# Decoder layer on one core: in self attention the keys are kept between the high parts of the queries, and the next element's moments and normalisation come earlier on VectorE

## What was changed

On ScalarE, in each turn that has a next group, `keep_k` (the bias is added to the projected keys, and they go from the bank of `p_work` to SBUF) moves from behind the four high parts of the queries to between the second and the third. On VectorE `moments(b + 1)` moves from behind `mask(0, 1)` to ahead of `maxima(0)` in the turn `g == 1`, and `normalise(b + 1)` from behind `maxima(3)` to ahead of `maxima(0)` in the turn `g == 2`. No instruction is added or taken away.

```diff
@@ ScalarE, in batch() @@
                         keep_max(b, g)
                         if after:
                             keep_q(*next_)
-                            high_q(*next_, 0, 1, 2, 3)
+                            high_q(*next_, 0, 1)
                             keep_k(*next_)
+                            high_q(*next_, 2, 3)
                         exps(0, 1)
                         if some:
                             keep_ka(*prev, at)
@@ VectorE, in batch() @@
                         if some:
                             make_e(*prev, at)
+                        if g == 1 and not last:
+                            moments(b + 1)
+                        if g == 2 and not last:
+                            normalise(b + 1)
                         maxima(0)
                         mask(0, 1)
-                        if g == 1 and not last:
-                            moments(b + 1)
                         maxima(1)
                         if g == 1 and not last:
                             dve.wait_ge(s["ln_stats"], TT * (b + 2))
@@
                         mask(2, 3)
                         maxima(3)
-                        if g == 2 and not last:
-                            normalise(b + 1)
                         maxima(4)
```

## What the kernel has to compute

```python
x = x + self_attn(layernorm(x))          # the change acts here
x = x + cross_attn(layernorm(x), ctx, ctx, mask)
x = x + ffn(layernorm(x))                # silu(x @ wg.T) * (x @ wu.T) @ wd.T

def self_attn(x):                        # q, k projected; v is x itself
    q, k = split(x @ w_attn.T + b_attn)
    y_ar = softmax(causal(q @ k.T / sqrt(32))) @ v
    e = v[1:] - y_ar[:-1]
    k2 = x[:-1] @ w_k2.T + b_k2
    qa = -leaky_relu(-q[1:] / sqrt(32), 0.02)
    ka = sigmoid(k2 / sqrt(32) * 0.02)
    y_ma = causal0(qa @ ka.T) @ e        # linear, no softmax
    return y_ar @ w_proj.T + b_proj + shift(y_ma) @ w_proj.T + b_proj
```

## The kernel as it stood

| What | Value |
|---|---|
| median of three runs | 2915.2 us |
| profiled execution, its time | 2913.42 us |
| its span | 2911.7 us |
| mean granted TensorE clock, share of full | 0.965 |
| TensorE matmul busy | 2648.5 us (91%) |
| VectorE busy | 1853.2 us (64%) |
| ScalarE busy | 1241.8 us (43%) |
| GpSimd busy | 303.1 us (10%) |
| turns of self attention: `turn_max` of the first and of the last | starts at 51.7 and 1124.5 us |

### Profiler output for the unedited kernel

How to read it: one execution, slowest core, us unless ns; L and a number is a source line. 1 busy time by engine, 2 the same in 40 slices (tenths; PEclk the granted TensorE clock), 3 DMA queues, 4 the chain that set the end, 5 groups by cost and what they waited for, 6 DMA issues and landing times. The chain is left out here.

```text
span 2911.7 us, 43072 instructions
## 1 busy us (share of the span) xinstructions
PE 2648.5 (91%) x15344; PEld 1748.3 (60%) x15344; DVE 1853.2 (64%) x2680; ACT 1241.8 (43%) x2216; POOL 303.1 (10%) x465
## 2 busy tenths in 40 slices
PE   7999999999999997588999999999999689999999
PEld 5666666666666665444554555445554278888887
DVE  5776776676766765567777787878777363333332
ACT  4454544444444443245455555555555232222221
POOL 1111112121211111100010100001010000000000
PEclk8999999999999998689999999999999899999999
DMA  3111211111111111311112111111111230000000
GB/s 120 30 48 41 52 42 47 44 45 44 45 44 45 44 30 37 119 44 34 48 48 69 54 47 47 51 44 47 44 51 34 74 114 29 29 33 30 31 33 18
DMA packets 62726, 140.93 MB, mean 48 GB/s; under 512 B 9352, under 2 KB 10376, under 8 KB 57480
## 3 DMA queue, kind: packets, MB, share of 16 engines
q1 hardware_dynamic: 62592, 138.97, 16.1%
HBM read 71.05 MB, written 25.17 MB: 33 GB/s over the span
## 5 line engine op out<-in xcount | busy, mean ns | idle before, releaser
L1805 DVE TENSOR_REDUCE xa_negmax<-xa_p_query 128x1 f32<-128x512 f32 x512 | 343.3, 688 | 181.3 <-PE xa_p_query L1462 175.4
L1647 ACT ACTIVATE xa_prob<-xa_p_key,xa_m_scale 128x512 f32<-128x512 f32 x512 | 337.0, 686 | 192.3 <-PE xa_p_key L1448 185.3
L904 DVE TENSOR_REDUCE sa_negmax<-sa_p_query 128x1 f32<-128x384 f32 (+3 forms) x384 | 226.9, 599 | 221.5 <-PE sa_p_query L487 220.4
L1462 PE MATMUL xa_p_query<-xa_ks,xa_qs 97*128 97x512 f32 x512 | 226.7, 447 | 14.0 <-DVE xa_negmax L1805 10.7
L1448 PE MATMUL xa_p_key<-xa_qs,xa_ks 98*128 98x512 f32 x512 | 210.1, 441 | 31.2 <-ACT xa_prob L1647 27.8
L1462 PEld LDWEIGHTS xa_p_query<-xa_ks,xa_qs 97*128 97x128 f32 x512 | 96.5, 190 | 173.6 <-DVE xa_negmax L1805 130.2
L2236 DVE SCALAR_TENSOR_TENSOR ff_h<-ff_pu,ff_silu 128x512 f32<-128x512 f32 x96 | 66.4, 692 | 209.9 <-ACT ff_silu L2158 209.6
L2158 ACT ACTIVATE ff_silu<-ff_pg 128x512 f32<-128x512 f32 x96 | 57.3, 597 | 293.5 <-PE ff_pu L2108 293.5
L1448 PEld LDWEIGHTS xa_p_key<-xa_qs,xa_ks 98*128 98x128 f32 x512 | 96.9, 196 | 138.2 <-ACT xa_prob L1647 98.4
L1479 PE MATMUL xa_p_out<-xa_prob,xa_v 128*32 128x512 f32 x1024 | 142.7, 630 | 36.1 <-ACT xa_prob L1647 23.1
L479 PE MATMUL sa_p_query<-sa_ks,sa_qs 96*128 96x256 f32 (+2 forms) x512 | 168.1, 372 | 4.0 <-DMA sa_ks<-sa_ks 1.6
(11 more groups left out here) (225 smaller groups left out, 5802.0 us busy)
## 6 DMA issues: line engine op xcount, KB each, us to landing
sa_rows<-in_x SPq DMA_DIRECT2D x8, 1024.0 KB, 6.3
sa_qs<-sa_qs SPq DMA_DIRECT2D x32, 256.0 KB, 2.9
sa_ks<-sa_ks SPq DMA_DIRECT2D x32, 256.0 KB, 2.9
sa_res<-in_x SPq DMA_DIRECT2D x8, 1024.0 KB, 5.5
x<-sa_res SPq DMA_DIRECT2D x32, 256.0 KB, 3.3
xa_rows<-x SPq DMA_DIRECT2D x8, 1024.0 KB, 5.5
xa_v_next<-in_ctx SPq DMA_DIRECT2D x8, 1024.0 KB, 5.4
xa_qs<-xa_qs SPq DMA_DIRECT2D x32, 256.0 KB, 2.9
```

Source lines behind the costliest of these rows:

```text
L904: dve.tensor_reduce(dst, src, AX_X, ALU.max, negate=True).then_inc(s["max_made"], 1)
L1462: pe.matmul(p_query[:, n % 2, :], qs[0:MAX_ROW, slot, h, qt * P:(qt + 1) * P], ks[0:MAX_ROW, slot, h, :], start=True, stop=True).then_inc( ...
L1647: act.activation(prob[:, n % P_RING, :], p_key[:, n % 2, :], ACT.Exp, scale=m_scale[:, 0:1]).then_inc(s["exp_made"], 1)
L1805: dve.tensor_reduce(negmax[:, h, qt:qt + 1], p_query[:, n % 2, :], AX_X, ALU.max, negate=True)\
```

## Measured

Slower: a run takes 1.0% more time than it did.

The kernel with the change takes 2940.5 us (median of 4 runs, 2935.9 to 2946.85), the kernel before 2913.28 us (4 runs); the ratio is 1.0100 with a 95% interval of 1.0079 to 1.0120. It is slower by 1.0%, 27 us. The profiled execution took 2935.9 us, 22.5 us more than that of the kernel before (2913.42 us).

What follows compares the result with a forecast made beforehand. The prediction took TensorE to set self attention's pace, waiting early in each turn on a gapless stretch of ScalarE. It summed 2915 + 12 - 7 to about 2920 us and expected 2921 us, range 2898 to 2948 us.

Steps and rivals of the forecast that it cites:

- The early wait comes back later: TensorE in self attention: the 0.89 us gained ahead of k2 is stood again before GpSimd's cut of the first probabilities.
- strongest way to the other side: Self attention: ScalarE's gap does not arise or slack absorbs it; earlier k2 counts, 31 x 0.5 + 7 us less, about 2893 us.
- ScalarE's new gap: ScalarE before the kept keys: idle some 0.4 us, delaying exponentials, cut and value matmuls; 12 us more in 31 turns.
- The moved normalisation: VectorE, ahead of the first row maxima: TensorE's 1.06 us wait before the transposes goes in 7 elements, 7 us less.
- The moments' move: VectorE, ahead of the first row maxima: no wait of TensorE was seen for the moments, so moving them brings nothing.
- The clock: TensorE's first value matmuls: gathered waits could bring half clock; 20 more turns at about 1.7 us would give 2955 us.
- likeliest case: Whole kernel: 2915 + 12 - 7, about 2920 us, expected 2921 us; within 0.5% has a chance of 0.50.
- The two terms that the sum did count: Self attention: ScalarE's gap, 12 us more in 31 turns, and the normalisation's wait removed, 7 us less in 7 elements.
- the term left out: TensorE's first value matmuls: more turns at half clock, about 1.7 us each, left open on top of the sum.

## Afterwards

### Why the prediction was right on the order of things and too low in its forecast

**The main cause.** The change costs 27 us (2940.5 against 2913.28 us) because TensorE's granted clock falls to half in 24 of self attention's 31 turns instead of 5 (26 falls instead of 6, where a longer low stretch counts as several), and each fall lengthens its turn by 1.53 us: 20 x 1.53 = 30.6 us, beside 29.2 us that self attention's turns grew by. Keeping the keys earlier took a wait of 0.89 us from one place of the turn and made one of 1.79 us where 0.35 us had been, right before the matmuls with the first probabilities. Seven matmuls of no use put into that wait (1.78 us of work), with ScalarE's order as changed, left one fall and took the time back to 2913.3 us, against 2907.1 us for the kernel before on that chip.

**The early wait comes back later: right.** The prediction said that what TensorE gains ahead of k2 it stands again before GpSimd's cut, since ScalarE's work up to the fourth exponential is the same. The trace shows the wait for the keys gone and 1.79 us ahead of the third key tile's scores. Nothing was gained by the earlier bank. That also answers the prediction's strongest way to the other side, that without a gap on ScalarE the earlier k2 projection would count, at 0.5 us a turn (a price for which it had no row): with the keys kept after three high parts there is no gap, k2 comes earlier, and a turn `g == 1` without a fall still takes 41.98 us.

**ScalarE's new gap: right, its price a little high.** Expected was a gap of 0.4 us and a turn longer by as much, 12 us in 31 turns. The gap is 0.42 us, but a turn without a fall grew by 0.27 to 0.28 us (41.98 to 42.25), so 8.7 us. Part was taken back on GpSimd: in the turn looked at, the fourth exponential ended 0.53 us later after the turn's start (9.96 against 9.43 us), but GpSimd's small addition ahead of the cut took 0.19 us instead of 0.44 us, so the cut began only 0.28 us later (10.18 against 9.90 us).

**The moved normalisation: right.** 7 us less were expected from 7 turns. With the two VectorE blocks moved and ScalarE as before such a turn is 1.25 us shorter, 8.8 us in seven; all turns together are 7.2 us shorter, and the kernel takes 2893.4 us, a ratio of 0.9934 (0.9909 to 0.9959). The moments' move brought nothing, as said: the turns `g == 1` stayed at 41.98 us.

**The clock: named as an open risk, and left out of the sum. This is the step that failed.** The prediction saw that one turn's value matmuls had run at half the clock after short waits, said that the change gathers those waits, priced 20 more such turns at about 1.7 us each, and gave 2955 us for it; but its likeliest case counted no fall at all, so it forecast 2921 us and gave 0.50 to no change. 20 more falls came, at 1.53 us each; that the number is the same is luck, as no row gave it. The range, 2898 to 2948 us, held the time near its upper end. The two terms that the sum did count cancel as measured (+8.7 and -8.8 us), so the whole outcome is the term left out. The trace before would have borne the step: a turn had waits of 0.89, 0.35 and 0.66 us within 7 us, the clock already fell in 5 of 31 turns, in 4 of them right at these waits, and the change put the 0.89 us to the 0.35 us.

The Trainium skill, "TensorE: Matmul & The Clock Gate", section "HAM oscillation — how this bites in real kernels", describes a loop that falls to the low clock and recovers in every round because of its waits for data. The trace shows the same pattern with waits for ScalarE, though not in every turn: falls at 592, 626 and 661 us in three turns running, none in the fourth, each gone again while TensorE was busy.

**Not settled.** Whether a given turn falls is not set by the wait alone: with the change, the 1.79 us came at 559 us with the clock at 1.00 and in the next turn, at 593 us, with a fall.

```profile
559.08 0.92 PE L461 MATMUL sa_p_key<-sa_qs,sa_ks 97*128 97x384 f32 x2 [1.79 <-ACT sa_prob_even L759]
...
557.00:559.00 2.00, 0.29 (x3) 0.05 (x1) 1.96 (x4) 1.95 (x5) 0.00 (x0) 1.00 0.00 0
559.00:561.00 2.00, 1.48 (x10) 0.66 (x14) 1.97 (x4) 1.92 (x5) 0.78 (x2) 1.00 0.77 133
```

The turns `g == 2` of four elements running stayed free in this way, while the clock fell in 5 of 7 turns `g == 1` with a wait of only 1.23 to 1.35 us. The runs show that the gathered wait makes falls frequent, and filling it makes them rare, not what picks the turns.

### What to carry to other kernels

Moving a wait of TensorE to another place is not neutral when its sum stays the same: put next to another short wait it brought the clock down in 24 of 31 turns here instead of 5, at 1.53 us a fall, more than the 0.89 us of the wait that was to be saved. With the keys kept one high part later the waits summed to about as much as before (50.0 against 47.2 us), and the clock still fell in 16 turns. Ahead of a reordering that only moves TensorE's idle time, look at the granted clock around the place where it will land; if the clock already falls there in some turns, put the falls into the sum and not into the margin. Of a change in two halves, time each alone: here one half gave 0.7% and the other took 1.2%.

### What the runs showed of the hardware that I had not expected

- Work of no use can pay for itself: seven more matmuls of 512 columns a turn, 1.78 us of TensorE's time, made self attention's turns 33.6 us shorter in all (1102.0 to 1068.4 us). They took up a wait, so that a turn `g == 1` is no longer than one without a fall (42.26 against 42.25 us), and they left one fall of 26.
- A wait of 1.13 us instead of 0.35 us in the place went with 19 falls (in 16 of 31 turns) instead of 6 (in 5), although TensorE's main waits at the start of the turns and for the normalised rows summed to less (50.0 us instead of 47.2 + 7.3 = 54.5 us, over 100 to 1090 us).
- GpSimd's small addition on one column took 0.44 us before, when it began at 577.90 us while VectorE's last subtraction of the key parts ran, and 0.19 us after, when it began at 593.12 us, behind the subtractions (590.19 + 2.77 = 592.96 us). The Trainium skill, "GPSIMD Engine Reference", section "Key points", says that GpSimd shares its SBUF interfaces with VectorE and contends with VectorE instructions that have two SBUF inputs; the subtraction has two, and these two durations agree. So do the traces of all six kernels: every one of these additions that took over 0.25 us (27 of 128 before, 6 of 128 after) began while such subtractions ran, and most of them ended 0.04 to 0.07 us after the subtractions did; beside VectorE's row maxima, whose one input is in PSUM, it took 0.19 or 0.20 us. No run was made to take it apart.

The addition in the timeline before, after, and with the keys after three high parts (where the subtractions ended at 577.69 us):

```profile
577.90 0.44 POOL L337 TENSOR_TENSOR sa_held<-sa_half 128x1 f32<-128x1 f32 x1 [22.14 <-ACT sa_prob_even L759]
```

```profile
593.12 0.19 POOL L337 TENSOR_TENSOR sa_held<-sa_half 128x1 f32<-128x1 f32 x1 [21.41 <-ACT sa_prob_even L759]
```

```profile
577.45 0.30 POOL L337 TENSOR_TENSOR sa_held<-sa_half 128x1 f32<-128x1 f32 x1 [20.99 <-ACT sa_prob_even L759]
```
